# A recurrence with rows, A term and trace moved, and one spare matmul per step

## The diff under test

In TensorE's order of a step, the momentum rows move from the end of the step (where they were made for the next step) to behind the error matmul, into a bank of their own; between the two stands a matmul of block_ones with 96 columns of the identity, whose output nobody reads. The x rows of the next pair move from the end of the odd step to behind its norm matmul, and the eps rows to the even step. The norm's two columns become one, which ScalarE combines ahead of the matmul instead of behind it. The A term, a VectorE reduction of gram with the next key, becomes a second matmul that accumulates into the y1 product, from eye_bn, which ScalarE makes from n2; its remaining scalar ka4 is made on GpSimd. GpSimd waits for the momentum rows instead of the error rows, and makes eye_n behind gram_bd.

```diff
 # TensorE
+            def eps_rows(fresh=False):
                 for c in range(C):
-                    mm(eps_bank[32 * c:32 * c + ROWS, :], eps_in[:, c, :], ident[:, :], start=True, stop=True)
+                    mm(e_bank[32 * c:32 * c + ROWS, P:2 * P], eps_in[:, c, :], ident[:, :], start=fresh, stop=fresh,
+                       skip_group_check=True)
...
-            def mg_rows(k_t, m_old, half):
+            def mk_rows(k_t, m_old):
                 for c in range(C):
-                    mm(e_bank[32 * c:32 * c + 2 * B, P + half * P:2 * P + half * P], k_t, m_old[:, c, :], start=False, stop=False,
-                       skip_group_check=True)
+                    last = mm(y1_bank[32 * c:32 * c + 2 * B, P:2 * P], k_t, m_old[:, c, :], start=True, stop=True)
+                last.then_inc(mk_ready, 1)
...
                     last.then_inc(err_ready, 1)
+                    mm(y1_bank[:, 2 * P:2 * P + FILL], block_ones[:, :], ident[:, 0:FILL], start=True, stop=True)
+                    mk_rows(next_rows(1 - par, 2 * B), m_old)
...
-                    pe.wait_ge(mg_ready, t + 1)
-                    pe.wait_ge(gsq_ready, t + 1)
-                    mm(y1_bank[:, 0:2], block_ones[:, :], mg_gg, start=True, stop=True).then_inc(gg_ready, 1)
+                    pe.wait_ge(nrm_ready, t + 1)
+                    mm(y1_bank[:, 0:1], block_ones[:, :], nrm, start=True, stop=True).then_inc(gg_ready, 1)
+
+                    if par == 1:
+                        pe.wait_ge(yt_ready, i + 1)
+                        x_rows()
+
+                    early = 3 - par
                     pe.wait_ge(pbd_ready, LEAD + t)
                     pe.wait_ge(sb_ready, LEAD + t)
-                    s_update(m_old, (0, 1, 2))
+                    s_update(m_old, range(early))
...
-                    s_update(m_old, (3,)).then_inc(s_ready, 1)
-                    pe.wait_ge(trace_ready, t + 1)
+                    s_update(m_old, range(early, C)).then_inc(s_ready, 1)
+                    flat_k = k_bd[:, :, :].rearrange("p n b -> p (n b)")
+                    pe.wait_ge(ebn_ready, t + 1)
                     pe.wait_ge(kbd_ready, t + 1)
+                    mm(y1_bank[:, N:2 * N], flat_k, eye_bn[:, :], start=True, stop=False)
                     pe.wait_ge(gram_ready, t + 1)
...
+                    mm(y1_bank[:, N:2 * N], flat_k, gram[:, :], start=False, stop=True).then_inc(y1_ready, 1)
-                    pe.wait_ge(mb_ready, t + 1)
-                    if par == 1:
+                    if par == 0:
                         pe.wait_ge(pair_ready, i + 2)
-                        pe.wait_ge(yt_ready, i + 1)
-                        pair_rows()
+                        eps_rows()
                     pe.wait_ge(sb_ready, LEAD + t + 1)
                     base_terms(next_rows(par, ROWS))
-                    mg_rows(next_rows(par, 2 * B), m_t[par], 1 - par)
+                    pe.wait_ge(mb_ready, t + 1)
 # VectorE
-                v.tensor_tensor_reduce(junk_g[:, :], e_bank[:, P + par * P:2 * P + par * P], g_row[:, :], 1.0, 0.0,
+                dve.wait_ge(mk_ready, t + 1)
+                dve.wait_ge(now_ready, t + 1)
+                v.tensor_tensor_reduce(junk_g[:, :], y1_bank[:, P:2 * P], g_row[:, :], now[par][:, F_TWICE], 0.0,
                                        ALU.mult, ALU.add, mg_col).then_inc(mg_ready, 1)
...
-                dve.wait_ge(afirst_ready, t + 1)
-                v.tensor_tensor_reduce(junk2[:, :], gram[:, :], now[par][:, F_NEXT], NS_B, a_first,
-                                       ALU.mult, ALU.add, a_col).then_inc(a_ready, 1)
...
-                dve.wait_ge(first_ready, t + 1)
-                v.tensor_tensor_reduce(junk[:, :], y1_bank[:, N:2 * N], gram[:, :], NS_C, first,
+                dve.wait_ge(ka4_ready, t + 1)
+                v.tensor_tensor_reduce(junk[:, :], y1_bank[:, N:2 * N], gram[:, :], NS_C, ka4,
 # ScalarE
                 a(junk_a[:, :], g_row[:, :], ACT.Square, accum_out=gg_col).then_inc(gsq_ready, 1)
                 act.wait_ge(gsq_ready, t + 1)
+                act.wait_ge(mg_ready, t + 1)
                 act.wait_ge(now_ready, t + 1)
+                a(nrm, gg_col, ACT.Identity, scale=rec_t[:, F_KK], bias=mg_col).then_inc(nrm_ready, 1)
                 a(gg_row[:, :], rec_t[:, F_ROW], ACT.Copy, scale=gg_col).then_inc(ggrow_ready, 1)
                 act.wait_ge(gg_ready, t + 1)
-                a(trace1, bank[6][:, 0:1], ACT.Identity, scale=rec_t[:, F_TWICE], bias=trace).then_inc(trace1_ready, 1)
-                act.wait_ge(trace1_ready, t + 1)
-                a(trace, bank[6][:, 1:2], ACT.Relu, scale=rec_t[:, F_KK], bias=trace1).then_inc(trace_ready, 1)
+                a(trace, bank[6][:, 0:1], ACT.Relu, bias=trace).then_inc(trace_ready, 1)
...
-                a(a_first, rec_t[:, F_KA], ACT.Copy, scale=n2).then_inc(afirst_ready, 1)
+                a(eye_bn[:, :], eye_bc[:, :], ACT.Copy, scale=n2).then_inc(ebn_ready, 1)
+                if par == 1:
+                    move_eps(i + 1)
                 copy_s(t)
-                act.wait_ge(a_ready, t + 1)
-                a(first, a_col, ACT.Copy, scale=n2).then_inc(first_ready, 1)
 # GpSimd
-                pool.wait_ge(err_ready, t + 1)
+                pool.wait_ge(mk_ready, t + 1)
...
+                pt(ka4, n4, now[par][:, F_KA], ALU.mult).then_inc(ka4_ready, 1)
                 pool.wait_ge(gram_ready, t + 1)
                 pt(gram_bd[:, :, :], spread(gram[:, :], 2, B), mask_cb[:, :, :], ALU.mult).then_inc(bd_ready, 1)
+                pt(eye_n[:, :], eye_ab[:, :], n2.broadcast_to([P, N]), ALU.mult).then_inc(eyen_ready, 1)
```

More of the change, by code:

```diff
@@ L31 @@
 ROWS = 32
+FILL = 96
 NCONST = 24
@@ L116, in field @@
             return slice(at_rec[0] - n, at_rec[0])
-        F_KQ, F_COL, F_ROW, F_NEXT = field(ROWS), field(1), field(N), field(N)
+        F_KQ, F_COL, F_ROW = field(ROWS), field(1), field(N)
         F_TINY, F_KA, F_KK, F_TWICE = field(1), field(1), field(1), field(1)
         REC = at_rec[0]
+        rec_at = t_at[0]
         rec = table(L + 1, REC)
@@ L153, in decoder_kernel @@
         eye_n = sb("eye_n", [P, N])
+        eye_bc = sb("eye_bc", [P, N])
+        eye_bn = sb("eye_bn", [P, N])
         u_eye = sb("u_eye", [P, N])
@@ L162, in decoder_kernel @@
         junk = sb("junk", [P, N])
-        junk2 = sb("junk2", [P, N])
         cols = sb("cols", [P, 20])
[L165 to L168, removed]
+        (mg_col, gg_col, nrm, u_col, trace, root, n2, ka4, y2_col, n1, n4, n5, r5, dummy) = (
+            cols[:, i:i + 1] for i in range(14))
         at = [0]
@@ L228, in decoder_kernel @@
         assert at[0] <= L * BN
-        rec_flat = rec[:, :, :].rearrange("p t f -> p (t f)")
+        rec_flat = tables[:, rec_at:]
         k_t = [rec_flat[:, i * 4 * S2:(i + 1) * 4 * S2].rearrange("p (g s) -> p g s", g=4) for i in range(2)]
@@ L290, in decoder_kernel @@
         base_ready, err_ready, g_ready = sem("base_ready"), sem("err_ready"), sem("g_ready")
-        mg_ready, gsq_ready, gs_ready, gg_ready, ggrow_ready = (
-            sem("mg_ready"), sem("gsq_ready"), sem("gs_ready"), sem("gg_ready"), sem("ggrow_ready"))
+        mk_ready, mg_ready, gsq_ready, nrm_ready, gs_ready, gg_ready, ggrow_ready = (
+            sem("mk_ready"), sem("mg_ready"), sem("gsq_ready"), sem("nrm_ready"), sem("gs_ready"), sem("gg_ready"),
+            sem("ggrow_ready"))
         u_ready, eye_ready, mb_ready, ur_ready = sem("u_ready"), sem("eye_ready"), sem("mb_ready"), sem("ur_ready")
-        trace1_ready, trace_ready, root_ready, n2_ready = (
-            sem("trace1_ready"), sem("trace_ready"), sem("root_ready"), sem("n2_ready"))
-        afirst_ready, a_ready, first_ready = sem("afirst_ready"), sem("a_ready"), sem("first_ready")
+        trace_ready, root_ready, n2_ready = sem("trace_ready"), sem("root_ready"), sem("n2_ready")
+        ebn_ready, ka4_ready = sem("ebn_ready"), sem("ka4_ready")
         rowu_ready, gramu_ready, gram_ready, bd_ready = (
@@ L481, in _ @@
             e_bank, up_bank, y1_bank, st_bank = bank[4], bank[5], bank[6], bank[7]
-            eps_bank = bank[0][:, P:2 * P]
             flat_p = p_bd[:, :, :].rearrange("p n b -> p (n b)")
@@ L487, in next_rows, with x_rows @@
                 return now_all[par][:, 0:n] if par == 0 else now_all[par][:, B:B + n]
-            def pair_rows():
+            def eps_rows(fresh=False):
                 for c in range(C):
-                    mm(eps_bank[32 * c:32 * c + ROWS, :], eps_in[:, c, :], ident[:, :], start=True, stop=True)
+                    mm(e_bank[32 * c:32 * c + ROWS, P:2 * P], eps_in[:, c, :], ident[:, :], start=fresh, stop=fresh,
+                       skip_group_check=True)
+            def x_rows():
                 for c in range(C):
@@ L522, in _ @@
             mm(st_bank[:, :], flat_p, zeros, start=True, stop=False, skip_group_check=True)
-            mm(e_bank[:, :], flat_p, zeros, start=True, stop=True, skip_group_check=True)
```

(71 more changed lines are left out.)

## The computation

```python
def newton_schulz(G):                      # one iteration
    X = G.T / (norm(G) + 1e-07)
    A = X @ X.T                            # 16 x 16
    Bm = b * A + c * (A @ A)               # a, b, c = 3.4445, -4.775, 2.0315
    return (a * X + Bm @ X).T

def step(S, m, xi, ki, qi, di):
    eps = di / (1.0 + di * sum(ki * ki))
    err = einsum('bdn,bn->bd', S, ki) - xi
    grad = (eps * err)[..., None] * ki[:, None, :]
    m = 0.9 * m + grad
    S = S - newton_schulz(m)
    y = einsum('bdn,bn->bd', S, qi)
```

## The kernel as it stood

| | before |
|---|---|
| time, median of 3 | 1329.2 us (1328.63 to 1332.77) |
| the profiled execution: its own time | 1326.91 us |
| its span | 1325.3 us |
| mean granted TensorE clock | 0.725 |
| TensorE matmul busy | 1154.4 us (87%) |
| TensorE weight load busy | 845.0 us (64%) |
| VectorE / ScalarE / GpSimd busy | 718.2 (54%) / 556.5 (42%) / 423.9 us (32%) |
| chain that ended last | TensorE 80%, VectorE 7%, ScalarE 5%, issue 4% |

### Profiler output for the unedited kernel

How to read it: one execution, slowest core, us unless ns; L and a number is a source line. 1 busy time by engine, 2 the same in 40 slices (tenths; PEclk the granted TensorE clock), 3 DMA queues, 4 the chain that set the end, 5 groups by cost and what they waited for, 6 DMA issues and landing times.

```text
span 1325.3 us, 28012 instructions
## 1 busy us (share of the span) xinstructions
PE 1154.4 (87%) x8768; PEld 845.0 (64%) x8768; DVE 718.2 (54%) x2414; ACT 556.5 (42%) x1612; POOL 423.9 (32%) x1543
## 2 busy tenths in 40 slices
PE   4868999988989988889889898988999999889993
PEld 2327677766777767767767676765666666655552
DVE  6495555555555556555655656544566556442224
ACT  1155454545555445545544545421444444431221
POOL 0004444444444444444444444420111111120112
PEclk9885565656566556656655656579999999879997
DMA  4005000000000000000000000005000000510112
GB/s 118 1 0 170 0 0 0 0 1 0 0 0 0 0 1 0 0 0 0 0 1 0 0 0 0 0 1 208 18 19 18 17 17 5 216 46 16 36 44 71
DMA packets 15917, 34.02 MB, mean 26 GB/s; under 512 B 6945, under 2 KB 10913, under 8 KB 14689
## 3 DMA queue, kind: packets, MB, share of 16 engines
q1 hardware_dynamic: 13760, 28.04, 6.3%
q0 software_dynamic: 2112, 5.51, 1.3%
HBM read 29.87 MB, written 5.51 MB: 27 GB/s over the span
## 4 chain that ended last, share of the span: by engine, by line
PE 80%; DVE 7%; ACT 5%; issue 4%; DMA 2%; POOL 1%; POOLq 0%; DVEq 0%; SPq 0%; ACTq 0%
PE bank L511 16%; PE spread_banks L602 6%; PE spread_banks L540 6%; PE bank L534 4%; PE bank L500 4%; PE bank L546 4%; PE bank L573 4%; PE bank L586 3%; PE bank L506 3%; DVE g_row L962 3%; PE spread_banks L491 2%; ACT s_b L1289 2%; PE spread_banks L773 2%; PE spread_banks L740 2%; PE bank L798 2%
## 5 line engine op out<-in xcount | busy, mean ns | idle before, releaser
L511 PE MATMUL bank<-outer,p_bd 128*128 128x128 f32 x448 | 134.5, 456 | 0.0
L1496 POOL TENSOR_TENSOR p_bd<-q_now,mask_b 128x128 f32<-128x128 f32 x112 | 45.4, 406 | 271.7 <-ACT q_now L1315 271.7
L540 PE MATMUL spread_banks<-g_row,block_ones 32*128 32x128 f32 x896 | 80.5, 443 | 58.5 <-DVE g_row L962 58.5
L511 PE MATMUL bank<-m_b,p_bd 128*128 128x128 f32 x456 | 117.1, 401 | 1.1 <-POOL p_bd L1496 1.1
L540 PEld LDWEIGHTS spread_banks<-g_row,block_ones 32*128 32x128 f32 x896 | 50.5, 267 | 105.3 <-DVE g_row L962 105.3
L1062 DVE TENSOR_REDUCE arena<-spread_banks 112x1 f32<-112x375 f32 x128 | 70.0, 547 | 79.3 <-PE spread_banks L602 78.6
L602 PE MATMUL spread_banks<-tables,arena 128*112 128x375 f32 x256 | 104.6, 492 | 9.3 <-ACT arena L1351 7.1
L511 PEld LDWEIGHTS bank<-outer,p_bd 128*128 128x128 f32 x448 | 109.0, 333 | 0.0
L1315 ACT ACTIVATE q_now<-q_one,cols 128x16 f32<-128x16 f32 x112 | 34.4, 307 | 159.5 <-DVE q_one L1002 159.5
L1513 POOL TENSOR_TENSOR arena<-tables,small 128x448 f32<-128x448 f32 x32 | 29.8, 932 | 218.0 <-PE spread_banks L602 177.3
L1351 ACT ACTIVATE arena<-spread_banks,arena 112x375 f32<-112x375 f32 x128 | 73.2, 579 | 60.9 <-DVE arena L1062 60.7
(11 more groups left out here) (269 smaller groups left out, 2651.9 us busy)
## 6 DMA issues: line engine op xcount, KB each, us to landing
tables<-in_w_r SPq DMA_DIRECT2D x8, 1536.0 KB, 12.2
arena<-in_ctx_t SPq DMA_DIRECT2D x8, 375.0 KB, 3.2
rows_dram<-in_c_zero SPq DMA_DIRECT2D x1, 1792.0 KB, 8.1
arena<-rows_dram POOLq DMA_DIRECT2D x14, 128.0 KB, 2.3
out_dram<-w_out POOLq DMA_DIRECT2D x14, 128.0 KB, 2.0
arena<-in_w_shared SPq DMA_DIRECT2D x1, 1536.0 KB, 6.6
mask_i<-in_mask SPq DMA_DIRECT2D x8, 187.5 KB, 3.5
arena<-in_xt SPq DMA_DIRECT2D x1, 896.0 KB, 4.8
```

Of the source, the lines that this page charges most:

```text
L511: last = mm(st_bank[:, c * P:(c + 1) * P], flat_p, m_old[:, c, :], start=False, stop=False, skip_group_check=True)
L540: last = mm(bank[c][:, 0:P], block_ones[32 * c:32 * c + ROWS, :], g_row[32 * c:32 * c + ROWS, :], start=True, stop=True)
L1496: pt(p_bd[:, :, :], spread(q_now[:, :], 2, B), mask_b[:, :, :], ALU.mult).then_inc(pbd_ready, 1)
```

## Expected

TensorE at the lower clock was taken to bound the recurrence; 15.3 us a pair low and 10.2 high, 70% high, gave 11.3 us, recurrence about 635 us, kernel 1329 - 133 = 1196 us, range 1120 to 1310.

## Timing with the edit

The kernel now needs 10.4% more time.

The changed kernel takes 1467.36 us (median of four, 1466.98 to 1468.50), against 1328.91 us for the kernel before: 1.1042 times as long, with a 95% interval of 1.1012 to 1.1071.

The account below looks back on a forecast made before the run.

Parts of the forecast that it names:

- with the hole gone I expect the clock to rise soon in each low stretch: In the 112-step recurrence: filling TensorE's wait for g_row raises the clock, 70% of the time high, mean pair 11.3 us.
- The hole of 0.56 us: TensorE's wait for g_row ahead of the rows matmuls, called its only steady hole at the lower clock.
- The rival: In the recurrence: clock stays near one sixth high, extra work is paid; 14.2 us a pair, 1357 us; slower given 0.14.
- The added narrow matmul replaces one hole by another: Reason given for the clock staying near one sixth high in the recurrence: 1357 us; slower given 0.14.
- The sum of work at half clock, 15.3 us a pair: Recurrence pair at the lower clock: 14.57 us, plus at most 4 x 0.58 us, less two holes of 0.56 us.
- two holes of 0.56 us: TensorE's waits for g_row ahead of the rows matmuls, taken off a pair's time at the lower clock.
- The bound of 0.58 us for each added matmul: The y1 matmul's time, taken as the most that the fill or the eye_bn matmul costs, two added a step.
- the case with all of the recurrence at half clock, 1418 us: All 56 pairs at 15.3 us: recurrence 857 us, kernel 1418 us.
- The work at full clock, 10.2 us a pair: Recurrence at full clock: 5.1 us a step, since removed links roughly pay for the added matmuls; all high, kernel 1132 us.

## Looking back

### Why the prediction was wrong

The forecast was 1196 us, faster, in a range of 1120 to 1310 us; the kernel took 1467.4 us, 138.5 us more than before.

**The main cause of the slowdown against the kernel before is the fill matmul on the chain: 86.6 us of the 138.5.** With it alone taken out of the changed kernel the time was 1380.7 us. The change put the momentum rows behind the fill and let the norm wait for them: VectorE multiplies them with g_row, ScalarE combines, and only then can the norm matmul start. At half clock the fill sets that back by 0.81 us a step (error matmul to norm matmul 2.91 us with it, 2.10 us without). The place decides this, not the matmul: put alone into the kernel before, where no momentum rows stand behind it and it lies inside the wait for g_row, it set the norm matmul back by 0.13 us only (1.84 to 1.97 us), and that kernel became faster, 1295.7 us, at a mean clock of 0.64 over the recurrence instead of 0.58.

**The second cause is the clock, some 45 us by this count, and the runs point to the narrow matmul that the change added to the y1 product.** In the kernel before, the mean granted clock over the recurrence was 0.58, that is, about a sixth of it at 2.4 GHz and the rest at 1.2. After the change it was 0.50 throughout. Without the fill, a pair at half clock takes 14.69 us against 14.57 us before, 7 us over 56 pairs; of the 52 us that this kernel lies above the one before, the remaining 45 are the lost stretches at full clock. One matmul of 16 columns, put into the otherwise unchanged kernel before, took the clock to 0.50 everywhere and the time to 1389.5 us, of which its own work is 16 us. The changed kernel with the eps and x rows put together again stood at 0.50 and 1454.8 us; with the 16-column matmul then left out (and the A term with it), it ran at a mean of 0.81 over the recurrence (in the execution of 1224.7 us) and took 1196.7 to 1224.8 us. That this matmul alone holds the clock of the change down is not shown: leaving it out also changes the numbers of the recurrence.

The two parts are counted at half clock and are not independent. The kernel of 1196.7 to 1224.8 us has the fill in it and is still faster than the kernel before. Of the 271 us between forecast and measurement, the prediction's own sums put 222 on the clock (1418 us with all of the recurrence at half clock, less 1196) and 49 on the work.

Point by point:

- *The step that failed first: "with the hole gone I expect the clock to rise soon in each low stretch", 70% of the time high.* The hole of 0.56 us did go, and no part of the recurrence ran at full clock. A TensorE without gaps in its records was not enough here: from 503.13 to 511.10 us the changed kernel is busy 7.96 of 7.97 us and stays at 0.50. The Trainium skill, page "TensorE: Matmul & The Clock Gate", section "What's actually happening", says "the default state is throttled, and activity releases the throttle". That half clock is where the recurrence stays agrees with this trace (0.50 over 866 us); that a busy stretch is released doesn't show in these eight microseconds, and the measurement decides.
- *The rival was named and under-sized.* "The added narrow matmul replaces one hole by another" was the prediction's way to the other side, at 14.2 us a pair and 1357 us. The runs point to that matmul for the clock; but the rival kept a sixth of the recurrence at full clock, where none was left, and slower was given a chance of 0.14.
- *The sum of work at half clock, 15.3 us a pair, was mis-sized: 16.30 us.* It set the fill against the hole of 0.56 us. The hole could hold the fill or the momentum rows, not both: fill and rows start 0.56 and 1.24 us behind the error matmul, and the norm depends on the second. The prediction looked at which engine had a hole, and did not follow the moved rows to who waits for them. It took two holes of 0.56 us off the sum, as the only steady ones. TensorE's waits in a pair were 0.56, 0.47 and 0.29 us (the last for s_b, in the even step), and the change left two of 0.30 us ahead of the norm matmul: 0.72 us went, not 1.12, while the work of a pair grew by 2.45 us. The bound of 0.58 us for each added matmul was too small for the fill (0.68 us to the next start) and too large for the 16-column one (0.28 us). So the case with all of the recurrence at half clock, 1418 us, was 49 us too low.
- *The work at full clock, 10.2 us a pair, was about right* where it could be seen: 10.43 us in the run without the 16-column matmul, which has two matmuls a pair less than the change.
- *The move of the rows of eps and x* away from the end of the odd step cost 12.6 us: with them put back the changed kernel took 1454.8 us.

What stays open: why this one matmul, 0.29 us of TensorE's time, matters so much to the clock. With a fill of 256 columns in place of 96 the changed kernel stayed at 0.50 too (1519.8 us). Where in the step the matmul stands was not varied by itself. One thing goes along with the clock in all eight kernels: in the three where it rises TensorE waits 0.29 us for s_b in the even step at half clock, and in the five that stay at 0.50 that wait is filled. Whether it is the matmul or the step's changed timing that counts, no run separates.

### What to carry to other kernels

A spare matmul to fill a hole is free only if nothing that another engine waits for is queued behind it: follow the moved work to its reader before counting the hole as room. When TensorE is the bound and its clock wavers between two levels, price a change in two sums, the work at each level and the share of time at each, and treat the second as unknown: it needs a run. A small matmul can cost far more than its own time if the stretches at full clock go with it: here 59 us, of which 16 were its own.

### What the runs showed of the hardware

- The mean granted clock of the recurrence answered to one small matmul a step: 0.58 before, 0.64 with a spare matmul of 96 columns, 0.50 with a spare one of 16 columns. It went from 0.50 to 0.81 when one of 16 columns was left out of the changed kernel with the eps and x rows together, and the A term with it.
- TensorE's recorded busy share didn't tell the clock in these kernels: 95% busy in the recurrence at 0.50 (826.14 of 866 us, the changed kernel), 89% busy at 0.58 (664.24 of 746 us, the kernel before), and 88% at 0.81 (566.46 of 646 us).
- Where the clock wavers, so does the time: four executions of the kernel before with the fill lay between 1284.11 and 1302.54 us, while the changed kernel, at 0.50 throughout, stayed within 1.5 us.
